# A router pass moved across the junction of two images, and a mixing matrix begun earlier

## The chip, the cores and the metric

The kernel runs on one core of a Trainium2 chip. The metric is device time in microseconds (us) of one launch, as the median of several runs. Times in profiles are counted from the start of the span. The engines are PE (TensorE, matmuls; PEld is its weight load), DVE (VectorE), ACT (ScalarE), POOL (GpSimd) and SP (SyncE, which issues DMAs).

## What is computed

A small vision model on 8 images, all in float32: a strided convolution makes 3136 tokens of 192 channels for each image, then come four residual blocks.

```python
h = _L0_tok_ref(x, L0_tok_W, L0_tok_b)
h = h + _L0_attn_ref(_layernorm(h, axis=-1), L0_attn_W_qkv, L0_attn_W_proj, L0_attn_b_proj, L0_attn_temp)
h = h + _L0_ffn_ref(_layernorm(h, axis=-1), ...)
h = h + _L1_attn_ref(_layernorm(h, axis=-1), ...)
h = h + _L1_ffn_ref(_layernorm(h, axis=-1), L1_ffn_ln_w, L1_ffn_w_router, L1_ffn_wi, L1_ffn_wo)
```

- The first attention works over channels: the 192 x 192 Gram matrix of the normalised tokens gives `q.T k` and the norms, a softmax within heads of 24 channels gives a matrix, and that with the value and output projections is one 192 x 192 mixing matrix for an image.
- The second attention is a causal linear attention over tokens, 12 heads of 16: queries and keys are rotated (rope), and three running sums of `k v` are weighed.
- The last block is a mixture of 16 experts: `argmax` of the router's softmax picks one expert for each token, at most 64 tokens of an image for each expert (in order of tokens); the other tokens pass on their normalised row. The router reads the fourth layer norm of the token (times an RMS factor).

## The kernel before, in words

Tokens lie as 28 chunks of 112 rows for an image, and 4 chunks are a quad: NQ = 7 quads. Each engine has its own program (`@block.tensor`, `.scalar`, `.vector`, `.gpsimd`, `.sync`) with its order written out by hand; engines meet only through counting semaphores (`S[...]` and the `Steps` objects such as `dB`, the steps of the mixing matrix on DVE). After `conv_stage()` and `front(0)`, a loop over `b` runs `back(b, more=True)` and `front(b + 1, after=b)`; the last image has `back(nb - 1, more=False)`, and then the experts run over all images.

**front(b, after)** is the first three blocks for image b, with the routing of the image before (`after`) woven in. It starts with the mixing stage (`stage_c` on PE, `mixed` on ACT and DVE): for each quad ACT normalises rows into `xh` (`first_normal`, L1115), PE transposes them in two pairs (`turn`, L450), ACT copies them to `xT` (`pair_out`, L1065), PE multiplies by `mix` into banks 6 and 7 (`tile_pair`, L458), and DVE adds the result to `hc` (`add_pair`, L1499) and takes statistics (`stats`, L1486 to L1495). A bank is filled again when `h1_ready` tells that DVE has drained it. POOL adds a bias to `hc` (L2142). With routing, DVE runs `route_choice` (L1602 to L1615: scale logits, maximum, first index, one-hot) before the first quad, `route_prob` behind it and `route_order` behind the second; ACT computes the exponential (`route_exp`), PE the counts (`route_sums`, L588 and L589). Quads 1 to 5 are a loop on PE and ACT. Then comes the hidden layer (L656 and L674), and then sums for the second attention.

**back(b, more)** is the second attention, quad by quad (`stage_h`). In quad i PE projects (`head`, L770 and L774), DVE rotates each of the 4 chunks (`rope`, L1898 and L1901), POOL adds the halves (`rotated`, L2185), PE turns keys and queries (L781), computes scores (L858), output (L890 from the running state, L908 from scores) and the update of the state (`new_state`, L869, which ACT copies to SBUF in `state_out`). DVE masks scores (L1924), weighs outputs (`weigh`, L1935), POOL sums and normalises them, and PE projects those of the quad before (`turn_outputs` L835, `project_outputs` L458), which DVE adds to `h` (`projected`, L1499, `h3_ready`). With `more`, the convolution of the next image runs in between (`conv_chunk`, L482, in `carried`), as does its Gram matrix (`gram_of`, L491 and L492, in bank 7).

The router pass of a quad runs two quads behind: ACT takes the root (`deviation_routed`, L1221), DVE inverts it and normalises the rows into `xh` (`routed`, L1969 to L1976, between `norms(i, 1)` and `projected(i - 1, 1)`), PE turns them (`turn_routed`, L791), ACT copies (`routed_turned`, L1230) and keeps the normalised rows (`x_out`, L1226), PE multiplies by the router's weights (`logits`, L800), ACT keeps the logits (L1236). Two quads are thus left at the end.

**The junction** is what stands behind the last quad's `stage_h`: the router passes of quads 5 and 6, the last output projections, and the chain of the next image's mixing matrix: `chain_gram` (DVE copies, L1557), `chain_mirror` (PE, L523; its copy g2 is L1562), `chain_products` (PE L530, DVE L1565 to L1567), `chain_logits` (PE L538 to L544, root on ACT L1092, DVE L1571 to L1581), `chain_exp` (ACT L1097), `chain_softmax` (DVE L1585 to L1589), `chain_projected` (PE L551, copy L1593) and `chain_mixing` (PE L559, copy L1597). `front(b + 1)` on PE first waits for that last copy. ACT's last work there is the root for the RMS factor (L1384).

## Time and profile before

| | |
|---|---|
| median of 3 runs | 5284.58 us (5274.58 to 5287.91) |
| the profiled run | 5283.45 us |
| its span | 5281.7 us |
| mean granted clock of TensorE | 0.924 |
| PE / DVE / ACT / POOL busy | 88% / 54% / 37% / 29% of the span |
| matmuls in the span | 54198 |

Eight images take some 605 us each, and the experts the last 320 us. Read the profile by stages: one image is a mixing stage, the hidden layer, sums, seven rotation quads and a junction. In the timelines a row is a group of like instructions: start, duration from first to last, engine, line, operation, output and inputs, count, and in brackets the engine's idle time before it with what ended it. A granted clock of 1.00 is 2.4 GHz, 0.50 is 1.2 GHz.

### The profile page before, as it was taken

How to read it: one execution, taken by the hardware profiler on the slowest of the kernel's cores; microseconds unless marked ns; L12 is line 12 of the kernel's file. 1: busy time of each engine (PE TensorE's matmuls, PEld its weight loads, DVE VectorE, ACT ScalarE, POOL GpSimd, SP SyncE). 2: the span in 40 equal slices, each digit the busy share in tenths (PEclk: the TensorE clock that was granted, in tenths of full speed). 3: DMA queues.
4: the chain of work that ended last, by engine and by line, in shares of the span. 5: the costliest groups of instructions: out<-in, count | busy, mean ns of one | idle time of the engine just before them, and what ended most of it. 6: DMA issues, size and time to landing. Idle time of an engine off the chain costs nothing. (4 is left out here: it accounts for less than half of the span.)

```text
span 5281.7 us, 145461 instructions
## 1 busy us (share of the span) xinstructions
PE 4652.2 (88%) x54198; PEld 3821.8 (72%) x54198; DVE 2843.1 (54%) x8045; ACT 1929.7 (37%) x4370; POOL 1552.2 (29%) x2206
## 2 busy tenths in 40 slices
PE   6989989898989989898898989899898989888698
PEld 6678767777678866787677876787677776776466
DVE  4346655565545664465545664566555655565432
ACT  2334443344324443343433443344433444344211
POOL 0123322333223321233123321233122332244244
PEclk8989989998999989899898989999799989899799
DMA  4001001000111001000111001110010001100233
GB/s 145 20 9 31 15 20 50 24 27 5 47 32 29 18 15 55 19 28 10 32 38 28 27 15 38 30 29 14 20 49 26 25 6 47 32 2 1 73 105 87
DMA packets 124735, 174.34 MB, mean 33 GB/s; under 512 B 6565, under 2 KB 116258, under 8 KB 122018
## 3 DMA queue, kind: packets, MB, share of 16 engines
q1 hardware_dynamic: 117794, 155.18, 9.7%
q0 software_dynamic: 6528, 13.51, 0.9%
q8 instruction: 276, 4.52, 0.4%
q14 instruction: 137, 1.12, 0.1%
HBM read 123.45 MB, written 45.23 MB: 32 GB/s over the span
## 5 line engine op out<-in xcount | busy, mean ns | idle before, releaser
L656 PE MATMUL PS<-xT,W 96*128 96x448 f32 x1344 | 561.7, 578 | 36.7 <-DVE U L1760 31.7
L482 PE MATMUL PS<-W,xs 128*112 128x192 f32 x2240 | 438.1, 349 | 84.3 <-DVE h L1499 43.3
L1935 DVE TENSOR_TENSOR U<-PS,cq 112x384 f32<-112x384 f32 x448 | 184.3, 453 | 562.9 <-PE PS L908 562.9
L656 PEld LDWEIGHTS PS<-xT,W 96*128 96x128 f32 x1344 | 271.9, 205 | 296.6 <-issue 286.3
L482 PEld LDWEIGHTS PS<-W,xs 128*112 128x112 f32 x2240 | 383.5, 189 | 108.3 <-issue 70.3
L1154 ACT ACTIVATE U<-PS,W 128x448 f32<-128x448 f32 x336 | 213.1, 634 | 662.9 <-PE PS L656 662.9
L674 PE MATMUL PS<-W,U 128*112 128x192 f32 x2688 | 450.2, 328 | 0.7 <-ACT U L1154 0.7
L674 PEld LDWEIGHTS PS<-W,U 128*112 128x112 f32 x2688 | 434.0, 177 | 3.5 <-ACT U L1154 1.8
L1924 DVE TENSOR_TENSOR U<-PS,W 112x336 f32<-112x336 f32 x896 | 392.1, 500 | 35.5 <-PE PS L858 25.9
L2142 POOL TENSOR_TENSOR hc<-hc,W 112x768 f32 x112 | 203.8, 1820 | 616.7 <-ACT xh L1115 479.4
L458 PE MATMUL PS<-W,xT 96*112 96x216 f32 (+1 forms) x1792 | 357.8, 344 | 17.5 <-ACT xT L1299 16.3
L1065 ACT ACTIVATE xT<-PS 96x448 f32<-96x448 f32 x448 | 230.4, 537 | 368.8 <-PE PS L450 367.2
L770 PE MATMUL PS<-W,xT 96*112 96x384 f32 x896 | 345.9, 510 | 13.2 <-issue 6.4
L2185 POOL TENSOR_TENSOR qk<-U 112x384 f32<-112x384 f32 x224 | 223.1, 996 | 446.3 <-DVE U L1901 445.9
L2148 POOL TENSOR_TENSOR U<-h,W 112x384 f32<-112x384 f32 x112 | 114.1, 1022 | 791.9 <-DVE U L1520 774.9
L2224 POOL TENSOR_TENSOR U<-U 112x192 f32<-112x192 f32 x224 | 127.7, 591 | 736.3 <-DVE hc L1939 595.3
L458 PEld LDWEIGHTS PS<-W,xT 96*112 96x112 f32 x1792 | 295.3, 178 | 39.1 <-ACT xT L1299 26.5
L450 PE MATMUL PS<-W,xh 112*96 112x112 f32 x1792 | 261.4, 277 | 62.2 <-DVE xh L1478 47.5
L1284 ACT ACTIVATE state<-PS 32x144 f32<-32x144 f32 x896 | 251.1, 280 | 170.2 <-PE PS L869 162.5
L450 PEld LDWEIGHTS PS<-W,xh 112*96 112x96 f32 x1792 | 204.7, 136 | 115.0 <-issue 87.6
L890 PE MATMUL PS<-state,U 128*112 128x192 f32 x1344 | 274.1, 342 | 6.7 <-DVE U L1935 6.3
L908 PE MATMUL PS<-U 112*32 112x48 f32 (+1 forms) x21504 | 276.5, 208 | 0.6 <-issue 0.4
(293 smaller groups left out, 9159.1 us busy)
## 6 DMA issues: line engine op xcount, KB each, us to landing
xs<-xin SPq DMA_DIRECT2D x112, 560.0 KB, 4.1
U<-packed SPq DMA_DIRECT2D x16, 1440.0 KB, 6.5
rows<-h SPq DMA_DIRECT2D x56, 343.0 KB
out<-U SPq DMA_DIRECT2D x56, 336.0 KB, 2.9
W<-wi SPq DMA_DIRECT2D x16, 576.0 KB, 4.8
hc<-wo_e SPq DMA_DIRECT2D x16, 576.0 KB, 5.7
W<-packed SPq DMA_DIRECT2D x1, 5472.0 KB, 15.6
W<-packed SPq DMA_DIRECT2D x1, 3840.0 KB, 13.7
```

Of the source, the lines that this page charges most:

```text
L450: t = tr(PS[0:DH, first + p, (2 * k + j) * T:(2 * k + j + 1) * T], xh[:, 2 * p + j, k * DH:(k + 1) * DH], ident[0:T, 0:T])
L458: m = mm(PS[0:T, bk, j * n:(j + 1) * n], x[:, k, 2 * p + j, :], weight[:, k, at:at + n], start=k == 0, stop=k == 1)
L482: m = mm(o, xs[:, p, plane, (2 * j + row) * OUTW:(2 * j + row + 2) * OUTW], conv_w[:, tap, :], start=tap == 0, stop=tap == TAPS - 1, skip_ ...
L656: m = mm(PS[:, 2 + f % 4, 0:4 * T], halves["fc1"][:, k, f * 128:(f + 1) * 128], xT[:, k, :, :].rearrange("p c t -> p (c t)"), start=k == 0 ...
L674: m = mm(PS[0:T, 6 + p, j * D:(j + 1) * D], hid[:, k, 2 * p + j, :], fc2[:, k, :], start=k == 0, stop=k == FT - 1)
L770: m = mm(bank(2 + c, T, 2 * D), xT[:, k, c, :], halves["wqkv"][:, k, 0:2 * D], start=k == 0, stop=k == 1)
L890: mm(PS[0:T, k // 2, (k % 2) * 12 * HD:(k % 2 + 1) * 12 * HD], qT[:, c % 3, k, :], state[:, c % 2, k, :, :].rearrange("p j d -> p (j d)"), ...
L908: m = mm(PS[at:to, n // 8, (n % 8) * 3 * HD:(n % 8 + 1) * 3 * HD], att[:, c % 2, k, j, at:to], v3[:, c, n, :, :].rearrange("p j d -> p (j ...
L1065: A(xT[:, :, 2 * p:2 * p + 2, :], bank(bk, DH, 4 * T).rearrange("p (k c t) -> p k c t", k=2, c=2), ACT.Copy).then_inc(S["xt_ready"], 1)
L1284: m = A(state[lanes, (c + 1) % 2, :, j, :], PS[lanes, 7, 0:9 * HD].rearrange("p (k d) -> p k d", k=3), ACT.Copy)
L1924: tt(att[:, c % 2, :, j, :], bank(2 + j, T, 3 * T).rearrange("p (k t) -> p k t", k=3), spread(tri, 1, 3), ALU.mult).then_inc(S["s_out"], 1)
L2185: tt(qk[:, c, :, 0:HD], rope1[:, c, :, :], rope2[:, c, :, :], ALU.add).then_inc(S["qk_ready"], 1)
```

## The change

- **Router in the rotations.** `routed` becomes `router_scale` (root inverted, at the start of a quad) and `router_pair` (rows of two chunks, behind `rope(i, 0)` and behind `rope(i, 1)`). ACT's root of a quad is taken at the end of the quad before.
- **Last two router passes.** Quad 5 is normalised in the last quad's `stage_h` (first pair) and just behind it (second pair), and its transposed rows go to `xR`, a piece of `U`, instead of `xT`. Quad 6 leaves `back`: its rows go to `xg`, it uses banks 4 and 5, and its steps are in the mixing stage of the next image (for the last image, behind `back`).
- **Mixing stage.** All quads are written out on PE, ACT and DVE. The routing steps stand behind other quads than before. PE's first transposes stand before its wait for the mixing matrix. POOL's wait for the router's rows goes behind its first seven bias additions, and a wait for the logits is added.
- **Mixing matrix.** `chain_gram` runs in the last quad, between two weighings; the other links stand earlier, and `h3_stats(NQ - 1)` comes behind the last of them.
- **State.** `new_state` and `state_out` of the last chunk of an image are left out (nobody reads that state); their semaphores are still counted up.

```diff
@@ tensor, front
-                pe.wait_ge(dB.sem, dB.value(b, "mix"))
-                hold(pe)
...
                 for p in range(2):
                     turn(b * (TPASS * NQ), p)
-                stage_c(0, True)
-                if after is not None:
-                    route_sums()
-                with pe.Fori(1, NQ - 1) as i:
-                    stage_c(i, True)
-                stage_c(NQ - 1, False)
+                pe.wait_ge(dB.sem, dB.value(b, "mix"))
+                hold(pe)
+                for i in range(NQ):
+                    stage_c(i, i < NQ - 1)
+                    if after is not None and i == 1:
+                        last_turned(after)
+                    if after is not None and i == 2:
+                        last_logits(after)
+                    if after is not None and i == 4:
+                        route_sums()
@@ tensor, stage_h
-                        new_state(i, c)
+                        if last and c == 3:
+                            pe.wait_ge(S["v3_ready"], 4 * (b * NQ + i) + 8)
+                            hold(pe)
+                            pe.wait_ge(S["st_out"], 4 * (b * NQ + i) + 4)
+                            pe.sem_inc(S["st_done"], 1)
+                        else:
+                            new_state(i, c)
@@ tensor, behind the last stage_h
+                if more:
+                    chain_mirror(b + 1)
                 pe.wait_ge(S["lg_out"], b * NQ + NQ - 1)
                 turn_routed(NQ - 2, 0)
+                if more:
+                    chain_products(b + 1)
                 pe.wait_ge(S["rt_xt"], 2 * (b * NQ + NQ - 2) + 1)
                 turn_routed(NQ - 2, 1)
-                logits(NQ - 2)
                 turn_outputs(NQ - 1, 0, last=True)
-                if more:
-                    chain_mirror(b + 1)
-                    chain_products(b + 1)
-                turn_outputs(NQ - 1, 1, last=True)
-                project_outputs(NQ - 1, 0, last=True)
+                logits(NQ - 2, xR)
                 if more:
                     chain_logits(b + 1)
+                project_outputs(NQ - 1, 0, last=True)
+                turn_outputs(NQ - 1, 1, last=True)
                 project_outputs(NQ - 1, 1, last=True)
-                pe.wait_ge(S["lg_out"], b * NQ + NQ)
-                turn_routed(NQ - 1, 0)
-                pe.wait_ge(S["rt_xt"], 2 * (b * NQ + NQ - 1) + 1)
-                turn_routed(NQ - 1, 1)
                 if more:
                     chain_projected(b + 1)
-                logits(NQ - 1)
-                if more:
                     chain_mixing(b + 1)
@@ scalar, front: behind mixed(0), mixed(1), mixed(2), mixed(3)
+                    if after is not None and i == 0:
+                        router_deviation(after, NQ - 1)
+                    if after is not None and i == 1:
+                        last_turned(after)
+                    if after is not None and i == 2:
+                        last_kept(after)
+                    if after is not None and i == 3:
+                        route_exp(after)
@@ scalar, behind the last stage_h
+                routed_turned(NQ - 2, 0, xR)
+                x_out(NQ - 2)
                 square_outputs(NQ - 1, 1)
-                routed_turned(NQ - 2, 0)
+                routed_turned(NQ - 2, 1, xR)
                 deviation(NQ - 1, 1)
-                routed_turned(NQ - 2, 1)
-                x_out(NQ - 2)
+                outputs_turned(NQ - 1, 0, 1)
                 logits_kept(NQ - 2)
-                outputs_turned(NQ - 1, 0, 1)
+                if more:
+                    chain_norm(b + 1)
                 outputs_turned(NQ - 1, 1, 1)
                 if more:
-                    chain_norm(b + 1)
-                deviation_routed(NQ - 1)
-                if more:
                     chain_exp(b + 1)
@@ vector, front
+                for i in range(NQ):
+                    mixed(i, first_normal if i == NQ - 1 else lambda: None)
+                    if after is not None and i == 0:
+                        last_routed(after)
+                    if after is not None and i == 1:
+                        last_square(after)
+                    if after is not None and i == 2:
+                        last_rms(after)
+                        route_choice(after)
+                    if after is not None and i == 3:
+                        route_prob(after)
+                    if after is not None and i == 4:
+                        route_order(after)
@@ vector, stage_h
+                    if behind:
+                        dve.wait_ge(S["turned"], 2 * (b * (TPASS * NQ) + 3 * NQ + i) + 4)
+                        routed_scale(i - 2)
                     for c in range(3):
                         rope(i, c)
+                        if behind and c < 2:
+                            routed_pair(i - 2, c)
...
-                    if behind:
-                        dve.wait_ge(S["turned"], 2 * (b * (TPASS * NQ) + 3 * NQ + i) + 4)
-                        routed(i - 2)
...
+                    if last and more:
+                        dve.wait_ge(S["st_out"], 4 * (b * NQ + NQ))
+                        hold(dve)
+                        chain_gram(b + 1)
                     variance(i, 0)
...
+                        routed_scale(NQ - 2)
                     deviation(i, 0)
+                    if last:
+                        routed_pair(NQ - 2, 0)
                     weigh(i, 3, last)
@@ vector, behind the last stage_h (new order)
+                if more:
+                    chain_mirrored(b + 1)
+                routed_pair(NQ - 2, 1)
                 variance(NQ - 1, 1)
+                if more:
+                    chain_products(b + 1)
                 deviation(NQ - 1, 1)
                 if more:
-                    chain_products(b + 1)
+                    chain_logits(b + 1)
                 projected(NQ - 1, 0)
                 projected(NQ - 1, 1)
...
                 if more:
                     chain_softmax(b + 1)
                     chain_projected(b + 1)
                     chain_mixing(b + 1)
...
+                h3_stats(NQ - 1)
```

## Rows read from the trace of the kernel before

**Rows 1.** head of the page: span, busy us, share and instructions by engine

```profile
span 5281.7 us, 145461 instructions
...
PE 4652.2 (88%) x54198; PEld 3821.8 (72%) x54198; DVE 2843.1 (54%) x8045; ACT 1929.7 (37%) x4370; POOL 1552.2 (29%) x2206
```

**Rows 2.** busy table: stretch, length, busy us (instructions) by engine, PEclk, DMA

```profile
633.80:671.50 37.70, 33.50 (x716) 28.59 (x714) 25.39 (x76) 16.38 (x45) 16.51 (x27) 0.95 0.01 2
671.50:709.10 37.60, 24.51 (x124) 21.35 (x121) 15.28 (x48) 11.60 (x23) 3.13 (x5) 0.66 0.00 1
709.10:748.10 39.00, 32.45 (x181) 28.82 (x181) 33.37 (x100) 22.78 (x45) 16.46 (x10) 0.85 0.14 47
...
4313.40:4350.90 37.50, 25.10 (x122) 21.72 (x121) 14.86 (x47) 11.18 (x22) 3.13 (x5) 0.62 0.00 1
```

**Rows 3.** timeline of the first junction, PE

```profile
674.55 0.56 PE L791 MATMUL PS<-W,xh 112*96 112x112 f32 x4 [3.04 <-DVE xh L1976]
...
681.72 5.34 PE L530 MATMUL PS<-W,U 96*96 96x192 f32 x16 [0.34 <-DVE U L1562]
...
698.76 0.95 PE L791 MATMUL PS<-W,xh 112*96 112x112 f32 x4 [6.56 <-DVE xh L1976]
...
702.70 3.03 PE L800 MATMUL PS<-W,xT 96*112 96x16 f32 x16
705.57 2.85 PE L559 MATMUL PS<-U,W 96*96 96x192 f32 x8
```

**Rows 4.** timeline of the same junction, DVE

```profile
673.06 2.20 DVE L1976 TENSOR_SCALAR xh<-h,mv,rs 112x192 f32<-112x192 f32 x4 [0.49 <-issue]
...
688.04 0.54 DVE L1567 TENSOR_TENSOR U<-PS,W 96x384 f32<-96x384 f32 x1
...
692.94 1.14 DVE L1486 BATCH_NORM_STATS2 bns<-h 112x6 f32<-112x192 f32 x4
...
694.87 1.36 DVE L1571 RECIPROCAL U<-U 96x194 f32<-96x194 f32 x1
...
697.30 0.35 DVE L1581 TENSOR_REDUCE rowm<-U 96x2 f32<-96x192 f32 x1
...
708.46 0.56 DVE L1597 COPY U<-PS 96x384 f32<-96x384 f32 x1 [4.96 <-PE PS L559]
```

**Rows 5.** busy table of two stretches of the mixing stage behind it

```profile
709.10:717.30 8.20, 7.88 (x30) 7.21 (x31) 6.80 (x10) 6.31 (x12) 3.77 (x2) 0.50 0.01 2
717.60:744.70 27.10, 22.57 (x143) 19.95 (x141) 23.19 (x77) 15.38 (x31) 10.98 (x7) 1.00 0.20 68
```

**Rows 6.** timeline of that mixing stage: PE, then DVE, then POOL

```profile
711.08 2.90 PE L458 MATMUL PS<-U,xT 96*112 96x192 f32 x8
...
719.21 1.47 PE L458 MATMUL PS<-U,xT 96*112 96x192 f32 x8
...
709.38 0.63 DVE L1602 TENSOR_TENSOR U<-U,rn 112x448 f32<-112x448 f32 x1
...
714.42 1.23 DVE L1615 TENSOR_TENSOR U<-U,posx 112x448 f32<-112x448 f32 x1
...
719.83 1.51 DVE L1495 COPY mv<-bnv 112x8 f32<-112x8 f32 x1
...
719.51 1.81 POOL L2142 TENSOR_TENSOR hc<-hc,W 112x768 f32 x1 [4.35 <-ACT xh L1115]
```

**Rows 7.** releases of line 482, PE waits of the last image, then a quad's rows

```profile
  DVE h L1499: 43.3, 28
...
PE PS L791 <- DVE h L1499: 6.7, 5, 1.5
...
1818.10 1.87 PE L482 MATMUL PS<-W,xs 128*112 128x192 f32 x10 [1.55 <-DVE h L1499]
...
1816.18 1.25 DVE L1976 TENSOR_SCALAR xh<-h,mv,rs 112x192 f32 x4 [0.27 <-DVE rs L1970]
...
1804.44 0.99 POOL L2185 TENSOR_TENSOR qk<-U 112x384 f32<-112x384 f32 x1 [0.56 <-DVE U L1901]
```

216 lines of the change are left out of this document (118 added, 98 removed).

## The prediction

> **What bounds the kernel now.** I read the page's head first [rows 1]: TensorE is busy 88% of the 5281.7 us span, so only what opens a gap on TensorE, or halves its clock, can matter. One image takes some 605 us, and eight follow each other. Then the busy table by stage [rows 2]. The reader is to see that the rotation quads are full of TensorE work (33.5 of 37.7 us at a granted clock of 0.95), while the junction between two images, from the last output matmul of the rotations (671.5) to the mixing matrix in SBUF (709.1), holds 24.5 us of it in 37.6 us at a clock of 0.66. The seventh junction (4313.4 to 4350.9) lasts 37.5 us at 0.62; there are 7 of them, so 7 x 37.5 = 263 us. In the mixing stage behind it (39.0 us, 7 with routing in them) VectorE is busy 33.4 us and TensorE 32.5 us: neither has room. Third, the timelines of the junction by engine [rows 3, 4], which show a single chain going back and forth between engines; fourth, a rotation quad [rows 7].
>
> **The junction, 37.5 us now.** The change takes the last quad's router pass out and starts the chain of the mixing matrix earlier. Four steps:
> - Rotation end to the start of the 16 products: 671.5 to 681.7 now, with a wait of 3.04 us for the normalised rows, transposes and router matmuls in front [rows 3]. The products now come behind the mirror transpose and one set of transposes, and wait only for the last weighing and the copy g2. With a VectorE operation of 0.8 us, the copy, and the normalisation of the first pair in front, I work out 2.2 us. Gain 8.0 (7.0 to 8.7).
> - The products: 5.34 us now, at half clock [rows 3]; at full clock eight matmuls of 192 columns take 1.47 us [rows 6], so sixteen 2.9. Whether the clock has fallen depends on the gap that is left, some 1.2 us idle out of 2.2. I take half of the difference: 1.2 (0 to 2.4).
> - Products of the norms (688.04 + 0.54) to the row maximum (697.6): 9.1 us now, in which the reciprocal (694.87) had to stand behind the statistics of the last quad (692.94) [rows 4]. The statistics go behind the mixing matrix; sixteen router matmuls and a wait for ScalarE's copy come ahead of the logits instead. Gain 1.4 (0 to 2.7).
> - Row maximum to mixing matrix: 11.4 us (697.6 to 709.0) now. The four normalisations, the wait of 6.56 us with two sets of transposes behind it, and 3.0 us of router matmuls between the last two products leave it [rows 3, 4]. What stays is the exponential, the softmax on VectorE (0.9), two products (1.5 and 2.85 us at half clock) and their copies. ScalarE loads its exponential table behind its copy of the second pair of outputs, which ends at about the row maximum. Gain 4.4 (3.0 to 5.6).
>
> Sum 15.0 us for a junction (about 10.5 to 18.5), to 22.5 us.
>
> **The mixing stage, 39.1 us now** (matrix copied to first matmul of the hidden layer). The router pass of the last quad isn't gone, it stands here. VectorE gets the statistics (1.9, from 692.94 to 694.87), scale and four normalisations (1.6), squares (0.5) [rows 4]: 4.1 us on an engine that was idle for 5.6 us, nearly all in waits that stay. The choice of experts (709.38 to 715.65, 6.3 us [rows 6]) moves from the stage's start to behind the third quad; its own cost stays, but now it stops TensorE in the middle, since a quad's matmuls wait until VectorE has drained the bank of the quad before. At the start it lay beside the first turns, which now run ahead of the matrix. ScalarE gets two copies, the rows, the logits; it is in order, so the third quad's transposed tile waits until router rows are normalised, turned and copied: I work out 1 us on the path. 39.1 + 4.1 + 1 = 44.2. TensorE gets 8 transposes and 16 small matmuls, 2.9 us at full clock. The clock isn't certain: after the junction it was at 1.2 GHz (0.50) until 717.3 and at 2.4 GHz from 717.6 [rows 5], and it rose under matmuls without a gap. With a gap of about 2 us for the router's rows and 4 us for the choice, I expect another stretch at half clock, where a group of eight matmuls costs 2.90 instead of 1.47 us [rows 6]; two quads so are 2 x 2 x 1.43 + 4 x 0.4 = 7 us, of which VectorE hides about half. Taken: 47.5, a loss of 8.4 us (3 to 14).
>
> **The rotation quads.** For quads 2 to 6, scale and normalisation of the router's rows move from between norms and second projection to behind the first ropes. The wait they caused is plain: TensorE's convolution matmuls stand 1.55 us for the second addition (L1499), in 28 quads, 43.3 us in all [rows 7]; 5 such waits of the last image are 6.7 us. Between the ropes VectorE is idle some 0.85 us before each, and two normalisations last 0.65 us (1.25 for four [rows 7]), so by their length they cost nothing. But they now run beside GpSimd's sums of 1.0 us [rows 7]. Four of them lasted 2.20 us at 673.06 beside GpSimd [rows 4] against 1.25; the copy of 719.83 lasted 1.51 us, and ended with GpSimd's operation of 719.51 + 1.81 [rows 6]. So a pair can lose up to one GpSimd sum. I work out that the third rope comes 1.0 us late (0 to 2.0), and the scores wait for the fourth rope. Gain 1.55 - 0.95 = 0.6 us for a quad (-0.45 to 1.55), four quads an image, and 0.7 for the last: 3.1 us an image.
>
> By the Trainium skill (SBUF - State Buffer, Who interferes with whom) the port pair of VectorE and GpSimd is an exclusive lock for a whole instruction, which speaks against this move. The rows of 719.51 and 719.83 agree. By the lock alone both pairs lose a whole GpSimd sum and the quad gains nothing; that is the third case below.
>
> **Small ones.** The last state update (24 matmuls, four copies) is left out: TensorE's 0.45 us lie in a gap before the weighed outputs, so 0. The removed loops (unrolled quads) cost and give nothing that I can see: 0 (-0.5 to +0.5 an image). GpSimd's wait for router rows and logits goes behind its bias additions, long before it needs them; SP's kept rows start later too, but VectorE first waits for them behind the first hidden layer (L656): 0. The last image has no chain behind it; its quads give 2 us, its tail 3, and the first image's turns 1.
>
> **Sum.** 7 x (15.0 - 8.4 + 3.1) = 68, + 6 = 74. 5281.7 - 74 = 5207.7 us of span, and the profiled run took 1.8 us more than its span (5283.45), 1.1 less than the median: 5209.5.
>
> **The rivals.**
> - All cheap: the clock stays at 2.4 GHz through junction and stage, GpSimd doesn't meet the pairs. Junction -18, stage +5, quads -7: 20 x 7 + 8 = 148, 5135 us. For it: less idle on TensorE in the junction. Against: the softmax chain keeps four trips between engines. 22%.
> - Locked pairs and a stage of 50 us: a pair waits out a whole sum in the rotations and a bias addition of 1.8 us in the stage. Junction -13.5, stage +11, quads +0.4: 2.1 x 7 + 3 = 18, 5265 us. 14%.
> - Slower: the mixing stage runs at half clock from first to last. On TensorE a quad then costs 2 x (2.90 + 0.95) = 7.7 us [rows 3, 6], seven are 54, with the router's matmuls and transposes 58: +19. With the junction at -15 and nothing from the quads, +4 x 7 = 28, 5311 us. It decides where the stage's loss passes 18 us, which takes a granted clock of about 0.6 there against 0.85 now [rows 2]. For it: the two new gaps. Against: the first quads come without a gap. 9%.
>
> **How the numbers follow.** The forecast has 55%; its own range is 5170 to 5250. Four cases give 5128 to 5270 for 8 in 10. About 0.3% (16 us) can be told from no change. Faster by more: the forecast, the cheap case and a small part of the third, 0.80; within: most of the third, 0.12; slower: 0.08.
>
> **What would show it.** Junction: 22.5 us, products starting about 2 us behind the last output matmul, mixing product directly behind the copy of t1. Stage: about 47.5 us with a gap on TensorE while VectorE chooses. Quads: the wait for L1499's successor gone, ropes 0.5 to 1 us later. Wrong if the stage grows by more than 14 us, or if the quads gain their full 1.5 us.

## The result and the profile after

The changed kernel takes 5250.88 us (median), the kernel before, run beside it, 5288.15 us: a ratio of 0.9926, 95% interval 0.991 to 0.9943. That is 37 us less, where the prediction's sum had 74 less (its 5209.5 us lie 79 below the kernel before as measured here). Eleven of its twelve runs spread from 5226 to 5266 us, those of before from 5275 to 5291; the twelfth took 19922 us at a granted clock of 1.00, once and for no reason that the record shows, and is left out.

First the head of the page after, to be read beside [rows 1]:

```profile
span 5244.9 us, 144210 instructions
PE 4643.9 (89%) x54006; PEld 3815.7 (73%) x54006; DVE 2905.8 (55%) x8045; ACT 1916.7 (37%) x4338; POOL 1550.7 (30%) x2206
```

TensorE's busy time moved by 8 of the 37 us (4652.2 to 4643.9): most of what was won is idle time. Next the busy table of after (stretch, length, busy us and instructions by engine in the order PE, PEld, DVE, ACT, POOL, granted clock, DMA), the stages of [rows 2], then a later junction and a quad of the loop:

```profile
629.00:664.80 35.80, 31.16 (x677) 27.04 (x675) 23.97 (x71) 13.90 (x37) 12.97 (x22) 0.90 0.01 3
664.80:688.50 23.70, 18.80 (x106) 16.06 (x100) 11.08 (x23) 7.91 (x16) 5.02 (x7) 0.69 0.01 1
688.50:738.30 49.80, 39.41 (x205) 35.15 (x203) 37.18 (x115) 25.71 (x51) 13.84 (x9) 0.81 0.12 37
...
1265.10:1283.20 18.10, 14.75 (x99) 12.94 (x99) 9.51 (x23) 7.91 (x16) 5.08 (x7) 0.95 0.01 2
...
1782.00:1825.10 43.10, 40.66 (x770) 35.45 (x769) 29.07 (x86) 19.71 (x53) 16.84 (x27) 1.00 0.00 0
```

A junction lasts 18.1 us where TensorE's clock stays up (0.95, two of the seven) and about 24 where it falls (0.69); the mixing stage has grown to 49.8 us. Put together from the first and last matmul of each stage, over all images:

| stage | before | after | measured | predicted |
|---|---|---|---|---|
| 7 junctions | 260.8 | 156.6 | -104.2 | -105 |
| 8 mixing stages | 310.8 | 375.2 | +64.4 | +58 |
| rotations of images 0 to 6 | 2099.7 | 2093.6 | -6.1 | -21.7 |
| rotations of image 7 | 251.0 | 257.7 | +6.7 | -2 |
| hidden layers and sums | 1823.7 | 1829.1 | +5.4 | 0 |
| tail | 416.5 | 413.5 | -3.0 | -3 |

Half of the forecast gain is thus missing, and most of it not in the part that was hard to work out, but in the rotation quads. Within these the steady quads of the loop (3 to 5) did gain, 44.1 to 43.1 us each where the clock stays up (44.4 to 43.0 in the mean), but the loop's first quad (quad 2) went from 47.3 to 49.2 us in the mean of seven images. TensorE's timeline and waits there, in image 3 (quad 2 from 2244 to 2293, counted from the first projection, L797, to that of the next quad):

```profile
2267.96 0.45 PE L873 MATMUL PS<-U 32*112 32x112 f32 x3 [0.95 <-issue]
...
2276.69 0.46 PE L884 MATMUL PS<-U,qk 112*32 112x48 f32 x24 [3.42 <-issue]
```

"Issue" is idle time in which the engine waits for nothing that the profile shows. Over the whole run (waits of TensorE by line: total, times, longest) these are, before and then after:

```profile
PE PS L869 <- issue: 10.7, 6, 1.9
```

```profile
PE PS L884 <- issue: 25.7, 8, 3.4
...
PE PS L873 <- issue: 17.4, 15, 1.5
```

L869 and L884 are the same line of code, the update of the state. Nothing in the diff touches this line in the loop, so the reason had to be looked for around it. In quad 2 alone, over images 0 to 6, such waits grew from 10.7 to 31.0 us. The DMA view of 2271 to 2279 us in slices of 0.2 us shows it (GB/s, and the queues):

```profile
GB/s 0 0 0 0 0 95 73 73 252 241 280 364 386 370 375 269 79 93 0 0 0 0 0 0 0 0 0 0 0 0 0 0 0 0 0 0 82 0 0 0
q1 hardware_dynamic: 528, 0.57, 25.1%
q8 instruction: 2, 0.03, 1.7%
```

There are two blocks of instructions of 16 KB in these 8 us. One stands alone (82 GB/s at 2278.2). The other starts at 2274.5, directly behind 528 packets of pixels for the next convolution (2272.1 to 2274.5), and TensorE goes on at 2276.69. In each of images 0 to 6, 7 blocks of this queue start within quad 2, against 6 in the kernel before; from the loop's second pass to its last none does in either. That became the theory: **on its first pass through the loop TensorE waits for blocks of its own instructions, and how long depends on where their borders fall against the loads.** The rival: the router's pairs, moved between the ropes, hold the first quad up.

### The profile page after: what moved, and what is told of

Read it like the earlier page. It is cut to its first block, busy times and chain, and to the rows that moved or that the text cites. A ratio compares the mean times of both kernels' runs of the same rounds, so it can differ in the third digit from the quotient of the medians.

```text
span 5244.9 us, 144210 instructions
## 1 busy us (share of the span) xinstructions
PE 4643.9 (89%) x54006; PEld 3815.7 (73%) x54006; DVE 2905.8 (55%) x8045; ACT 1916.7 (37%) x4338; POOL 1550.7 (30%) x2206
## 4 chain that ended last, share of the span: by engine, by line
PE 59%; issue 21%; DVE 8%; POOL 7%; ACT 2%; DMA 1%; POOLq 0%; DVEq 0%; ACTq 0%; SPq 0%
PE PS L683 10%; PE PS L701 7%; PE PS L460 7%; PE PS L484 5%; PE PS L1042 3%; PE PS L923 3%; PE PS L873 2%; PE PS L452 2%; PE PS L1052 2%; PE PS L905 2%; POOL U L2294 2%; POOL qk L2255 2%; PE PS L808 2%; POOL U L2298 2%; PE PS L758 1%
## 5 line engine op out<-in xcount | busy, mean ns | idle before, releaser
L460 PE MATMUL PS<-W,xT 96*112 96x216 f32 (+1 forms) x1792 | 373.6, 354 | 22.5 <-ACT xT L1344 21.4
L797 PE MATMUL PS<-W,xT 96*112 96x384 f32 x896 | 346.7, 511 | 14.4 <-ACT xT L1083 7.0
L460 PEld LDWEIGHTS PS<-W,xT 96*112 96x112 f32 x1792 | 306.0, 184 | 47.6 <-ACT xT L1344 34.2
L873 PE MATMUL PS<-U 32*112 32x112 f32 x5376 | 251.8, 281 | 53.3 <-DVE U L1982 34.3
L923 PE MATMUL PS<-U 112*32 112x48 f32 (+1 forms) x21504 | 280.1, 208 | 2.0 <-issue 2.0
```

The lines of the kernel that those rows point to most:

```text
L460: m = mm(PS[0:T, bk, j * n:(j + 1) * n], x[:, k, 2 * p + j, :], weight[:, k, at:at + n], start=k == 0, stop=k == 1)
L797: m = mm(bank(2 + c, T, 2 * D), xT[:, k, c, :], halves["wqkv"][:, k, 0:2 * D], start=k == 0, stop=k == 1)
L873: m = mm(PS[0:T, 2 + j, k * T:(k + 1) * T], kT[lanes, k, :], qT[lanes, c % 3, k, :], start=True, stop=True)
L923: m = mm(PS[at:to, n // 8, (n % 8) * 3 * HD:(n % 8 + 1) * 3 * HD], att[:, c % 2, k, j, at:to], v3[:, c, n, :, :].rearrange("p j d -> p (j ...
```

## The experiments

Ratios are against the kernel before on the same chip (the changed kernel: 0.9926). "Quad 2" and "steady" are quad times from the trace, means of images 0 to 6 (steady: quads 3 to 5). Sums over the rotations are those of the profiled execution. Where several edits are combined, the diffs are those shown at the single ones.

### Where the rotations' gain went

**e1_rot_only.** Only the rotation part of the change, in the kernel before.

```diff
...
+                    if behind:
+                        dve.wait_ge(S["turned"], 2 * (b * (TPASS * NQ) + 3 * NQ + i) + 4)
+                        routed_scale(i - 2)
                     for c in range(3):
                         rope(i, c)
+                        if behind and c < 2:
+                            routed_pair(i - 2, c)
...
-                    if behind:
-                        dve.wait_ge(S["turned"], 2 * (b * (TPASS * NQ) + 3 * NQ + i) + 4)
-                        routed(i - 2)
```

> The kernel before, with only the rotation part of the change: scale and pairs of the router's normalisation between the ropes, ScalarE's root a quad earlier. The question is where the gain of the rotation quads went: the quads inside TensorE's loop became 1.0 us shorter each (44.1 to 43.1), but the rotations of images 0 to 6 together only 6.1 us, since the loop's first quad became 2 to 3 us longer. Theory A (the longer first quad has nothing to do with the move; it comes from TensorE's instructions lying elsewhere, and TensorE's program is the same here as before): the loop's first quad stays at 45.8 to 49.5 us, and the whole gains 8 x (5 x 1.0) = 40 us at most, 30 us likely: 5258 beside 5288, ratio 0.9943. Theory B (the first quad is longer because the pairs run beside GpSimd's sums there): first quad 48 to 51 us as in the changed kernel, and the whole gains 6 to 16 us: ratio 0.997 to 0.999.

Measured: 5260.12 us, ratio 0.9943 (0.9928 to 0.9958). Quad 2 46.1 us, steady 43.1; the rotations of images 0 to 6 22.7 us shorter, of the last image 2.9. Theory A, and 6 blocks in quad 2 as before. The prediction had 21.7 and 2: with TensorE's program unchanged the term's total was right, though not its parts. Quads 2 to 5 gained 1.2, 1.8, 1.0 and 1.4 us, where 0.6 each was forecast, and the last quad lost 2.1 where 0.7 less was.

**e2_no_rot.** The changed kernel with this part undone.

```diff
...
                     norms(i, 1)
+                    if behind:
+                        dve.wait_ge(S["turned"], 2 * (b * (TPASS * NQ) + 3 * NQ + i) + 4)
+                        routed_scale(i - 2)
+                        for p in range(2):
+                            routed_pair(i - 2, p)
```

> The changed kernel with scale and normalisation of the router's rows back between the second norms and the second addition in quads 2 to 6 and 7; all else stays. Theory A (the move is worth 1.0 us a quad, the first quad's extra time comes from the instructions' place and stays): the quads in the loop go back to 44.1 us, TensorE's wait of 1.5 us for the second addition is back, the loop's first quad stays at 48 us or more, the whole is 30 us slower than the changed kernel: 5281, ratio 0.9987. Theory B (the move itself cost the first quad): 5 to 15 us slower than the changed kernel, 5256 to 5266, ratio 0.994 to 0.996, first quad back at 46 to 49 us.

Measured: 5316.43 us, ratio 1.0051 (1.0036 to 1.0066). The rest of the change, alone, is slower than no change. The wait for the second addition is back, as in [rows 7]:

```profile
PE PS L484 <- DVE h L1543: 45.4, 28, 1.6
...
PE PS L884 <- issue: 26.2, 8, 3.7
```

and the wait for instructions stays, quad 2 at 50.9 us. A's mechanism holds, its size does not: I expected 5281. In this kernel 8 of the 21 quads 3 to 5 of images 0 to 6 contain 3.4 us at half clock and last 45.7 in place of 44.2 us. The two parts of the change don't add: 0.57% won (e1) and 0.51% lost (e2), but 0.74% won together. Without the move the rotations of images 0 to 6 are 53.6 us longer than in the kernel before, with it 6.1 shorter.

**e9_pe_unrolled.** The kernel before with one loop of TensorE written out, the term that my prediction counted at 0.

```diff
-                with pe.Fori(1, NQ - 1) as i:
+                for i in range(1, NQ - 1):
                     stage_c(i, True)
```

> The kernel before with one edit: TensorE's loop over quads 1 to 6 of the mixing stage is written out. No instruction is added to what is executed save the loop's own; what changes is where TensorE's later instructions lie. My prediction counted this term at 0 (half a microsecond an image either way). Theory A (the rotation loop's first pass waits for blocks of instructions, and how long depends on where their borders fall against the loads of pixels): quad 2's mean leaves 47.3 us by 1.5 us or more, with waits of TensorE's own at another line than L869 or of another length, and the time moves by 10 to 25 us either way; if the layout comes out like that of the changed kernel, slower: 5298, ratio 1.003. Rival (the term is 0 as predicted, and the changed kernel's long first pass comes from the rest of the edit): ratio within 0.0015 of 1, quad 2 at 47.3 us within 0.7.

Measured: 5346.99 us, ratio 1.0111 (1.0093 to 1.013), 64 us slower by the medians: theory A's direction, far beyond its 10 to 25 us. (The loop is over quads 1 to 5, not 1 to 6.) Quad 2 went from 47.3 to 51.4 us, and the waits of its own lines look like those of the changed kernel:

```profile
PE PS L869 <- issue: 26.3, 9, 3.4
...
PE PS L482 <- issue: 19.8, 16, 3.0
...
PE PS L858 <- issue: 10.8, 12, 1.5
```

A block starts at 2336.6, where a load of pixels ends, and TensorE stands 3.4 us behind it. By my count of the written program the rotation loop now begins at instruction 3048 of TensorE's program, the number of the changed kernel; before it was 2912. The count takes a matmul as two instructions, though in the trace each float32 matmul of the program is two matmuls and two weight loads, so the distances are larger than it says. The blocks that start in quads 0, 1 and 2 say the same without a count: 5, 6 and 7 here and in the changed kernel, 6, 6 and 6 in the kernel before. Of the profiled run's 75 us, the rotations of images 0 to 6 account for 39.7 and the last image's for 6.5; 16 lie in the hidden layers and sums, 7 in junctions and mixing stages and 5 ahead of the first image, and their cause wasn't tried.

**e5_late_load.** The load of pixels waits for the weighed outputs as well; TensorE's program is untouched.

```diff
                     sp.wait_ge(S["conv_done"], 2 * g + p + 1)
+                    if behind is not None:
+                        hold(sp)
+                        sp.wait_ge(S["o_done"], behind + 2 * p + 2)
+                        hold(sp)
...
```

> The changed kernel, in which SyncE's load of the next rows of pixels (280 KB, 2.4 us of DMA) starts behind the weighed outputs in place of directly behind the convolution, some 2.5 us later in the first half of a quad and 1.5 us later in the second. TensorE's program is the same to the instruction. In the loop's first pass of the changed kernel TensorE stands 3.4 us before L884 in every image, a block of 16 KB of instructions lands at 2274.47 directly behind such a load (2272.0 to 2274.5), and the wait ends at 2276.69. Queue theory (the block stands behind the load in the DMA engines): the wait of 3.4 us before the state update falls to 1.2 us or less, the first pass from 49.2 to some 47 us, the whole is 10 to 17 us faster than the changed kernel: ratio 0.9895 to 0.991, if no other block falls behind the moved load. Rival (the wait is the fetch of a block itself, the load only stands beside it by chance): the wait stays at 3.4 us and the time within 5 us, ratio 0.992 to 0.994.

Measured: 5235.32 us, ratio 0.9923 (0.9899 to 0.9946). By the trace the queue theory is borne out in part: the wait before the state update is gone from 3.4 to about 1.9 us in each image (1.2 or less was expected), and quad 2 from 49.2 to 46.5 us. In image 3 the block starts 0.5 us behind the start of the outputs (L929, 2277.21) and not 2.5 us behind it (L923, 2272.06).

```profile
PE PS L890 <- issue: 14.1, 8, 2.0
```

(L890 here is L884.) In time the theory wasn't confirmed: 0.9923 is within the interval of the changed kernel, where the rival had it. Nearly half of the block's wait is the load in front of it, and the other 1.9 us is there without one. (One load is 560 KB by the DMA view, not the 280 of the text on record.)

**e4_peeled, e8_both, e12_three.** The changed kernel with quad 2 in front of TensorE's loop; the same with e3's edit below; the same with the late load too.

```diff
-                with pe.Fori(2, NQ - 1) as i:
+                stage_h(2, routed=True)
+                with pe.Fori(3, NQ - 1) as i:
                     stage_h(i, routed=True)
```

> The changed kernel with quad 2 taken out of TensorE's loop and written out ahead of it, so that the loop begins at quad 3; nothing else changes. In the changed kernel quad 2, the loop's first pass, takes 48 to 51 us against 43.1 of the later ones, and its trace shows waits of TensorE's own of 3.4 and 0.95 us. Theory A (these are instructions fetched on the first pass): quad 2, now straight code, falls to 44 to 46 us and quad 3 rises to 46 to 49 us, the sum within 1 us of now: ratio within 0.003 of the changed kernel's 0.9929. Theory B (quad 2 is long because of the work in it, the first quad with a router's pass): quad 2 stays at 48 us or more and quad 3 at 43. A third outcome, both near 44 us, would say that straight code isn't held and that the place of the loop in memory decides; then the whole is 20 to 30 us faster than the changed kernel, ratio 0.988.

> The changed kernel with both: quad 2 written out ahead of TensorE's loop, and one normalisation behind each of the four ropes. Alone the first gave ratio 0.9845 and the second 0.9890 against 0.9929 for the changed kernel. If the two are independent (TensorE's instructions wait on the first pass, VectorE's order on every pass) they add: 5210 - 18 = 5192 us, ratio 0.981 (0.979 to 0.983). If the gain of the first came from where quads and loads fall in time, the shorter quads move the loads again and part is lost: ratio 0.984 or more.

> The changed kernel with quad 2 written out, single normalisations behind the ropes, and the later load of pixels. If the three gains add in full (loop's first pass free of waits): below the kernel with two of them, which had a median of 5196 us: 5180, ratio 0.981. If writing out quad 2 and moving the load both remove the same wait, the load adds nothing to the other two: ratio 0.983 to 0.987.

Measured: 5209.26 us (0.9845), 5196.02 (0.986, 0.9827 to 0.9893), 5215.39 (0.988, 0.9861 to 0.99). In e4 quad 2 falls to 43.2 us and quad 3 rises to 45.3: 3.8 us an image, near the third outcome, and this although more blocks are fetched (325 for 278). In e8 the gains of e4 and e3 don't add, which was its second case. The late load brings nothing on top, as the second theory of e12 had it (0.988, for 0.987 at most).

**e10_before_peeled.** The same edit in the kernel before.

> The kernel before with only quad 2 taken out of TensorE's rotation loop. In the changed kernel this gave 42 us. If the gain belongs to the layout of the changed kernel alone (its wait of 3.4 us before the state update), little comes here: the first pass of before waits 1.9 us at L869, so at most 2 us an image: ratio 0.997 to 1.0. If any first pass of a loop costs what straight code doesn't, quads 2 and 3 together fall by 4 us or more, ratio 0.993 to 0.995.

Measured: 5413.5 us, ratio 1.0249 (1.0233 to 1.0265). Both theories fell. Not the first pass alone, each pass of the loop now waits at its head; the row is the first matmul of quad 5 in image 3, and the queue is that of the whole page:

```profile
2418.20 2.89 PE L770 MATMUL PS<-W,xT 96*112 96x384 f32 x4 [5.79 <-issue]
```

```profile
q8 instruction: 450, 7.37, 0.6%
```

Before it was 276 blocks. Here every pass fetches its code again, and quads 3 to 5 last 50.1, 53.6 and 47.1 us.

**e13_pad64, e14_pad128.** The changed kernel with 64 and with 128 idle instructions at the start of TensorE's program (each raises a semaphore that nobody waits for), and no other edit.

```diff
+            for _ in range(64):
+                hold(pe)
             conv_stage()
             front(0)
```

> The changed kernel with 64 semaphore increments on TensorE at the start of its program, in the 119 us in which it has hardly begun; nothing else. Every later instruction of TensorE lies 64 instructions further on. Theory A (the place of the rotation loop against the borders of the 16 KB blocks, and against the loads of pixels, sets what its first pass costs): the wait of 3.4 us before the state update changes length or line in all images, quad 2 leaves 49.2 us by more than 1 us, and the whole moves by 8 us or more, either way; if the loop then needs one block more than is held, each pass pays 4 to 6 us at its head and the whole is over 100 us slower. Rival (the place does nothing by itself, only loops written out or peeled do): quad 2 within 0.7 us of 49.2, the wait of 3.4 us in its place, ratio within 0.003 of 0.9926.

> As the run with 64, with 128 semaphore increments. Theory A: again another pattern of waits than with 0 or 64, quad 2 elsewhere than 49.2 us, and the same bound of over 100 us if the loop doesn't fit. Rival: ratio within 0.003 of 0.9926 and quad 2 at 49.2 us.

Measured: 5214.39 us, ratio 0.9853 (0.9839 to 0.9866), and 5413.03 us, ratio 1.0228 (1.0214 to 1.0242). Waits of TensorE, e13 and then e14 with its queue:

```profile
PE PS L884 <- issue: 15.6, 12, 2.0
```

```profile
PE PS L797 <- issue: 127.1, 28, 6.2
...
q8 instruction: 473, 7.75, 0.7%
```

L797 is the head of a quad. The place of the code decides by itself, over a span of 199 us between kernels that compute the same in the same order. With 64 quad 2 is back at 6 blocks and 46.2 us, and the rotations of images 0 to 6 are 24.7 us shorter than before, the last image's the same within 0.1. The whole is 77 us faster than before, and 74 was forecast, but that it comes so near is luck in part: of the 32 us between the profiled runs of e13 and of the changed kernel 25 are in the rotations, and the rest is in junctions (-12), mixing stages (-7), hidden layers and sums (+10) and the start (+2).

**e18_before_pad8.** Whether the edge can be named.

> The kernel before with 8 semaphore increments on TensorE at the start of its program, nothing else. Its rotation loop begins at instruction 2920, place 104 in a block, which is the place of the run with 128 idle instructions in the changed kernel. Block theory (880 instructions have to lie within the four blocks that stay at hand): each pass of the loop waits 4 to 6 us at its head (L771 to L775), some 200 more blocks of instructions are fetched, and the time is 110 to 170 us longer: ratio 1.021 to 1.032. Rival (the two slow kernels were slow for another reason, such as the peeled quad or the length of the whole): 8 increments change nothing, ratio within 0.002 of 1.

Measured: 5275.35 us, ratio 0.9985 (0.9974 to 0.9995), 276 blocks. The block theory in this exact form fell: place 104, as I counted it, is slow in one kernel and not in the other. The rival's ratio holds (within 0.002 of 1), but not that eight instructions change nothing: they took L869's wait from 10.7 us (six times) to 1.9 us (once), and quad 2 from 47.3 to 44.6 us. So the place matters down to eight instructions, but where its edge lies is open. My count can't give it: it has 880 instructions for the loop, while the trace has 768 matmuls, 768 weight loads and 64 others in one pass, 1600 in all, and the first pass fetches 6 or 7 blocks and not 4.

### The pairs between the ropes

**e3_single.** One normalisation behind each of four ropes.

```diff
                         rope(i, c)
-                        if behind and c < 2:
-                            routed_pair(i - 2, c)
+                        if behind:
+                            routed_one(i - 2, c)
...
                     rope(i, 3)
+                    if behind:
+                        routed_one(i - 2, 3)
```

> The changed kernel with one normalisation behind each of the four ropes in place of two behind each of the first two. In the trace of the changed kernel the first of a pair takes 0.37 to 0.41 us and the second ends about 0.1 us behind the running GpSimd sum (0.65 and 1.05 us), so the ropes come 0.8 us late. Lock theory (a VectorE operation that starts just before GpSimd's sum isn't held, the second one is): the single ones cost 0.4 us each and hold no rope, a quad of the loop takes 42.3 instead of 43.1 us, and the whole is 8 x 5 x 0.7 = 28 us faster than the changed kernel: 5223, ratio 0.9877. Rival (each operation beside GpSimd meets a sum once, wherever it stands, or the ropes aren't what the scores wait for): a quad stays within 0.3 us of 43.1, ratio 0.991 to 0.995.

Measured: 5232.59 us, ratio 0.989 (0.9871 to 0.9909). Steady quads 42.5 us, for 42.3 expected and 43.1 in the changed kernel; the time fell by 18 us and not by 28, with the expected ratio (0.9877) inside the interval. The rows: a pair of the changed kernel beside GpSimd's sum, then three singles of e3.

```profile
1822.70 1.34 DVE L1656 TENSOR_SCALAR xh<-h,mv,rs 112x192 f32<-112x192 f32 x2
...
1822.86 1.06 POOL L2255 TENSOR_TENSOR qk<-U 112x384 f32<-112x384 f32 x1 [0.27 <-DVE U L1982]
```

```profile
1738.04 0.66 DVE L2056 TENSOR_SCALAR xh<-h,mv,rs 112x192 f32 x1
...
1739.97 0.37 DVE L2056 TENSOR_SCALAR xh<-h,mv,rs 112x192 f32 x1
...
1741.91 0.37 DVE L2056 TENSOR_SCALAR xh<-h,mv,rs 112x192 f32 x1
```

The pair ends at 1824.04, 0.12 us behind the sum (1823.92); two of the singles started 0.16 and 0.17 us ahead of a sum of 1.06 us and took 0.37, the first met the end of an earlier operation of GpSimd (1738.58), and took 0.66. The lock theory holds for what stands second, not for what is already running.

### The mixing stage

Here the changed kernel's TensorE shows (image 3, 1883 to 1933) the gap that was predicted, and VectorE, from the choice on, a single idle over 0.4 us (1.67 us):

```profile
1897.85 1.75 PE L460 MATMUL PS<-U,xT 96*112 96x192 f32 x8 [1.87 <-ACT xT L1083]
...
1913.12 2.90 PE L460 MATMUL PS<-U,xT 96*112 96x192 f32 x8 [2.06 <-DVE hc L1543]
```

**e7_filler.** Sixteen matmuls whose result nobody reads, in the gap.

```diff
                         last_logits(after)
+                        for n in range(16):
+                            mm(PS[0:DH, 2, (n % 2) * D:(n % 2 + 1) * D], halves["wvT"][:, 0, 0:DH],
+                               halves["wo"][:, 0, :], start=True, stop=True)
```

> The changed kernel with sixteen matmuls of 192 columns put on TensorE behind the last quad's logits, into a bank that nothing reads: they compute nothing that is used and fill the gap in which VectorE chooses the experts (2.9 us at full clock). The clock's share of the mixing stage is measured by it: with it kept busy, clock theory says that half-clock time in the stage (18 us of a stage of 48.6) falls by 7 us or more and the stage by 2.5 to 3.5 us, 7 x 3 = 21 us faster, ratio 0.9885. Rival (VectorE sets the pace from the choice on, TensorE's clock is hidden in the stage): the half-clock time falls but the stage stays within 1 us of 48.6, or grows by up to 2 us where the filling stands ahead of needed work; ratio 0.991 to 0.996.

Measured: 5252.74 us, ratio 0.9946 (0.9928 to 0.9965). Half-clock time in a stage with routing fell from 18.0 to 10.4 us, and the stage from 49.1 to 48.5: the rival. Behind the filling (5.42 us in this row for 32 matmuls, two for each that is written, and not 2.9 as I had reckoned) TensorE goes on at full clock, and then waits for VectorE all the same:

```profile
1910.66 5.42 PE L625 MATMUL PS<-W 96*96 96x192 f32 x32
1915.92 1.47 PE L460 MATMUL PS<-U,xT 96*112 96x192 f32 x8
...
1931.06 3.83 PE L460 MATMUL PS<-U,xT 96*112 96x192 f32 x16 [2.35 <-DVE hc L1546]
```

**e6_choice_split.** The choice cut in two, inside `route_choice` too (not shown).

```diff
...
                     if after is not None and i == 3:
-                        route_prob(after)
+                        route_first(after)
                     if after is not None and i == 4:
-                        route_order(after)
+                        route_prob(after)
+                    if after is not None and i == 5:
+                        route_order(after)
```

> The changed kernel with the choice of experts in the mixing stage cut in two: scale, maximum, difference and comparison stay behind the third quad, the last three operations go behind the fourth, the probabilities behind the fifth, the order behind the sixth. In the changed kernel TensorE stands 3.7 us behind the whole choice and then runs its next matmuls at 1.2 GHz (2.90 us for eight). Theory A (the gap is what costs, by itself and by the clock): no gap over 1.5 us is left, the stage goes from 48.6 to 44 to 45 us with 5 to 8 us less at half clock, 7 x 4 = 28 us faster than the changed kernel, ratio 0.9875. Theory B (VectorE's own work of 37 us and the order of the stage set the time): the stage stays within 1.5 us of 48.6, ratio 0.991 to 0.9945.

Measured: 5278.32 us, ratio 0.9979 (0.9957 to 1.0); the stage grew to 53.1 us. Neither theory. I had left TensorE's sums in their place, and they need the choice:

```profile
1941.91 1.84 PE L611 MATMUL PS<-U,W 112*112 112x448 f32 x2 [3.98 <-DVE U L1694]
```

A gap was moved and not removed; the run says nothing on cutting the choice as such.

**e11_later_copy.** The router's steps a quad later on all engines, ScalarE's copies behind the third quad's tiles.

```diff
...
-                    if after is not None and i == 1:
+                    if after is not None and i == 2:
                         last_turned(after)
-                    if after is not None and i == 2:
+                    if after is not None and i == 3:
                         last_kept(after)
...
```

> The changed kernel with the router's pass in the mixing stage spread wider: ScalarE's copies of the turned rows go behind the third quad's tiles instead of in front of them, and what follows (logits, choice, probabilities, order, sums) stands one quad later on TensorE, ScalarE and VectorE. In the changed kernel TensorE waits 1.87 us for the third quad's tile behind these copies and VectorE 2.6 us in turn, and from the choice on VectorE has no idle left. Theory A (VectorE sets the pace of the stage, and idle of VectorE ahead of the choice is what can be won): the wait of 1.87 us is gone, the stage gains 1.5 to 3 us, 7 x 2 = 14 us faster than the changed kernel: ratio 0.990. Rival (the choice, a quad nearer to the end, now holds up the first tile of the hidden layer by as much as was won): stage within 1 us of 49, ratio 0.992 to 0.9955.

Measured: 5219.05 us, ratio 0.9878 (0.986 to 0.9896). The stage is 44.9 us in the mean of seven, 4.2 shorter, twice what I expected; the wait of 1.87 us is gone. Theory A. Two things moved at once, ScalarE's copies and the choice; which of them gives how much wasn't told apart.

**e15_single_later, e16_peel_single_later, e17_placed.** The gains together: e3 and e11; with the peeled quad; with 64 idle instructions instead.

> The changed kernel with single normalisations behind the ropes and the later copies in the mixing stage. TensorE's loops are as in the changed kernel. Alone they gave ratio 0.9890 and 0.9878 against 0.9926 for the changed kernel. If they add: 0.984 (0.982 to 0.986), some 5198 us. If one takes from the other: 0.987 or more.

> The same two and quad 2 written out ahead of TensorE's loop. If all add: the changed kernel's 0.9926 less 0.008, 0.004 and 0.005, that is 0.976 (5155 us), with 0.974 to 0.980. If the peeled quad's gain hangs on where the loop lies (nothing here moves TensorE's rotation loop by more than a few instructions, so it should hold): else 0.982 or more.

> The changed kernel with single normalisations, later copies, and 64 idle instructions ahead on TensorE (its rotation loop begins at instruction 3112, place 40 in a block, as in the run with 64 alone, ratio 0.9853). If the gains add: the two gave 0.9865 against 0.9926 without the idle instructions, so 0.9853 - 0.006 = 0.979, 5180 us, quads of the loop at 42.5 us, its first at 45.5, mixing stage 44.5. If the time depends on where all these fall in time and not on their sum: 0.983 to 0.986.

Measured: 5223.26 us (0.9865, 0.985 to 0.988), 5201.59 (0.9823, 0.9806 to 0.984), 5188.41 (0.9818, 0.9795 to 0.9842). In the trace the parts keep what they had alone (e17: steady quads 42.5, quad 2 46.1, stages 44.5 us), but the sums of ratios don't come about: the junctions of e17 take 24.2 us in the mean, 169.1 together, against 139.8 in e11 and 145.0 in e13, with 111 us at half clock for 43 and 55. Why the clock falls in one junction and not in another is open, and each of these sums is of one execution. So e15 lies between its two cases, e16 in its second, and e17 (0.979, or 0.983 to 0.986) in neither. By ratio e17 and e16 are the fastest, and both beat both kernels.

## Why the prediction was half right

- **The junction, -15.0 a piece.** Right: 14.9. The products start 1.1 us behind the last output matmul (2.2 forecast), and the mixing product stands directly behind the copy of t1. The mean of 22.4 us hides two kinds, 18 and 24; 22.5 was taken as a middle, and no junction has it, so the close hit is luck in part. The short kind, nearly all at full clock, lies just outside the range (a gain of 19 for 18.5 at most). The sixteen products take 2.84 us in it (2.9 worked out), and in the first junction, of the long kind, as well:

```profile
1265.03 0.29 PE L525 MATMUL PS<-W,U 96*96 96x96 f32 x1
...
1266.22 2.84 PE L532 MATMUL PS<-W,U 96*96 96x192 f32 x16 [0.24 <-DVE U L1606]
...
1279.27 0.89 PE L553 MATMUL PS<-W,U 96*96 96x192 f32 x4 [1.49 <-DVE U L1635]
1280.81 2.48 PE L561 MATMUL PS<-U,W 96*96 96x192 f32 x8 [0.65 <-DVE U L1639]
```

- **The mixing stage, +8.4.** Nearly right: +9.6 (49.1 for 47.5). The mechanism was as described, VectorE's added work and a gap at the choice. e7 shows that of VectorE's work and TensorE's clock the first is the one that counts; e11, where moving ScalarE's copies and the choice together gave 4.2, suggests that the "1 us" for the copies was too little.
- **The rotation quads, -3.1 an image.** Right as a mechanism. The total is right where the code keeps its place (e1: 22.7 of 21.7 us; e13: 24.7), but by luck: the quads of the loop gained some twice what was forecast, and the last quad took the surplus away. The pair ended 0.12 us behind a GpSimd sum. By the Trainium skill (SBUF - State Buffer, Who interferes with whom) whoever issues first gets the shared ports for the whole instruction, and the other blocks; the rows agree: the operation that ran when the sum began was not held, the one behind it was. My third case had both pairs lose a whole sum; one operation of a pair was held, and so the quads gained 1.0 and not 0.6 us, nor nothing.
- **The written-out loops, 0.** This is the step that failed, and it wasn't argued: "cost and give nothing that I can see" is true of the instructions that run and not of those that are fetched. Measured against e1, the place of TensorE's code took 16.6 us from images 0 to 6 (22.7 to 6.1) and 9.6 from the last (-2.9 to +6.7), 26 of the 37 us by which the profiled run misses the -74. Done alone (e9) the writing out costs 64 us by the medians (75 in the profiled run, 39.7 of these in the rotations of images 0 to 6), and moved on by 64 instructions (e13) nearly all comes back. No run keeps the loop in the changed kernel; that its loss is this one rests on e9, which has the same 5, 6 and 7 blocks and the same wait of 3.4 us, and on e13. The term has no fixed price: against the kernel before, e2 has it at 53.6 us there.
- **Hidden layers and sums, 0.** Off by 5.4 us in the profiled run. These stages come in several lengths in all kernels, before too: the sums last 81 us with 14 us at half clock, or 84 to 87 with 21 to 31. The long one came in one image of before and in four of after; what picks it wasn't tried. That a stage was untouched by the diff didn't hold its time. The remaining 6.6 us are the mixing stage.
- **Last quad, -0.7.** Wrong: 39.4 to 40.5 us (means). e1 has 41.5 with TensorE's program unchanged, so it isn't the place of the code alone; time at half clock in that quad rose from 3.4 us to 6.8 in most images of the changed kernel and to 10.2 in some of e1. The loop is left for new code here, and TensorE's waits named "issue" in this quad, over images 0 to 6, are 0.5 us in before, 8.9 in the changed kernel and 10.1 in e1: these too look like waits for instructions, at another time. Not tried further.
- **Last state update, first image's turns, tail.** As predicted, as far as their size can be seen.

The chances named faster as likeliest, and that came. The time lies 0.9 us outside the forecast's own range (5170 to 5250) and inside the wider one of the four cases (5128 to 5270), and the gain is half of the one worked out. All the rivals were about waits and the clock, and none about fetching code; the wider range held the result without naming its cause.

## What to carry to other kernels

An edit that writes out or cuts a loop moves all later code of that engine, and a large loop behind it can lose or gain more by that than the edit is about. Look at the waits named "issue" at lines that the diff doesn't touch and at the count of instruction blocks (here 276 to 278 when the loop stays at hand, 325 when it does with quad 2 in front of it, 450 and 473 when not), and before judging such an edit run it a second time with some idle instructions ahead. Where an operation of VectorE shall stand between others beside a busy GpSimd, put single ones, not pairs.

## What the runs showed of the hardware

- 64 idle instructions on TensorE, outside every loop, changed the time from 0.9926 to 0.9853 of before, 128 to 1.0228. In e14 TensorE waits 127.1 us at the head of quads, up to 6.2 us at a time, and quads 3 and 4 last 52.9 us in place of 43.1. The loop of 1600 instructions (trace, one pass) is not fetched again in the changed kernel, and in each pass in e10 and e14, which fetch 7 to 9 blocks in each of quads 3 to 5. The Trainium skill (Advanced Engine Details and Errata, ISA Cache) gives TensorE 128 KB for instructions in lines of 16 KB or 256 instructions, and also says "Only 2 cache lines!". By the second this loop would never stay, which the changed kernel contradicts. By the first there are 8 lines, and an estimate from these figures is that 1600 instructions lie in 7 or 8 of them, by where they begin; so little room would fit what the runs show, but no run shows it to be the reason.
- A block of 16 KB behind a load of pixels (560 KB, 2.5 us) held TensorE for 3.4 us, without a load in front 1.9 us. Behind the 3.4 us ten matmuls of the convolution took 3.42 us, in place of 1.79 before it (2278.19 and 2268.68 in image 3). The Trainium skill (Runtime: NRT & Kernel Launch, Instruction fetch mechanics) calls crossing into a block "mostly hidden"; in the straight code of quads 0 and 1 here that was so (6 blocks each in the kernel before, and no such wait in images 0 to 6), but not on the first pass through this loop.
- A VectorE operation that had begun when GpSimd's sum of 1.06 us began ran on in 0.37 us; the one behind it ended 0.12 us after the sum.
